# First context block loaded ahead of the value weights, identity transposes at the beginning, and new instruction orders in a gated cross-attention kernel

**Trace summary.** The page is one execution under the profiler, slowest core; times in us unless marked ns, Lnnn a source line. Parts: engine busy times, 40 slices in busy tenths (PEclk is TensorE's granted clock), DMA queues, the critical chain, the costliest instruction groups (busy, mean ns, idle before and its releaser), DMA issues.

```text
span 391.1 us, 7257 instructions; the slowest of 8 cores (388.0 to 391.1 us)
## 1 busy us (share of the span) xinstructions
PE 371.1 (95%) x2055; PEld 317.4 (81%) x2055; DVE 284.6 (73%) x433; ACT 229.8 (59%) x389; POOL 264.1 (68%) x203
## 2 busy tenths in 40 slices
PE   0899999999999999999999999999999999989986
PEld 0899698868988898978988888887988889858772
DVE  1676669866886459876887459876898379989852
ACT  2466547952876418853776519754676538868610
POOL 0204807787579937798489837799397938999901
PEclk9999999999999999999999999999999999999999
DMA  6953021023400051012300052012300030080000
GB/s 171 315 203 109 28 107 28 1 55 109 134 2 2 2 214 28 1 55 108 115 22 2 0 175 69 3 54 71 146 28 2 1 109 2 7 292 1 3 0 28
DMA packets 7207, 27.38 MB, mean 70 GB/s; under 512 B 1152, under 2 KB 2176, under 8 KB 4992
## 3 DMA queue, kind: packets, MB, share of 16 engines
q1 hardware_dynamic: 7168, 26.92, 20.7%
HBM read 26.65 MB, written 0.26 MB: 69 GB/s over the span
## 4 chain that ended last, share of the span: by engine, by line
PE 86%; DVE 4%; issue 3%; ACT 3%; DMA 2%; SPq 1%; POOL 0%; DVEq 0%; ACTq 0%; POOLq 0%
PE psum L1197 28%; PE psum L1198 26%; PE psum L1199 26%; PE psum L1246 4%; DMA x_in<-in_x 2%; DVE running_max L828 1%; PE psum L1529 1%; ACT pT_hi L550 1%; ACT scoresT L511 1%; ACT scoresT L534 1%; SPq L301 0%; POOL pT_lo L389 0%; PE psum L1524 0%; DVE v_lo L816 0%; DVE acc L889 0%
## 5 line engine op out<-in xcount | busy, mean ns | idle before, releaser
L389 POOL TENSOR_TENSOR pT_lo<-scoresT,pT_hi 128x512 fp32r<-128x512 f32 (+1 forms) x104 | 132.4, 1298 | 60.7 <-ACT pT_hi L550 60.6
L511 ACT ACTIVATE scoresT<-psum 128x512 f32<-128x512 f32 (+1 forms) x104 | 60.7, 596 | 33.7 <-PE psum L1199 23.7
L828 DVE TENSOR_TENSOR running_max<-psum,running_max 128x512 f32<-128x512 f32 (+1 forms) x88 | 60.4, 687 | 23.2 <-ACT scoresT L511 19.2
L550 ACT ACTIVATE pT_hi<-scoresT 128x512 fp32r<-128x512 f32 (+1 forms) x104 | 62.1, 625 | 10.2 <-PE psum L1199 8.6
L840 DVE TENSOR_TENSOR scoresT<-scoresT,psum 128x1024 f32<-128x1024 f32 (+1 forms) x64 | 62.0, 1011 | 6.7 <-PE psum L1246 6.7
L856 DVE TENSOR_TENSOR psum<-psum,scoresT 128x512 f32<-128x512 f32 x88 | 61.1, 694 | 5.0 <-DVE psum L856 0.5
L534 ACT ACTIVATE scoresT<-scoresT 128x1024 f32<-128x1024 f32 (+1 forms) x64 | 56.5, 895 | 9.6 <-DVE scoresT L840 9.3
L1197 PE MATMUL psum<-wv_hi,ctx_lo 128*128 128x256 f32 (+1 forms) x208 | 59.5, 286 | 0.5 <-DVE wv_lo L927 0.5
L1199 PE MATMUL psum<-wv_hi,ctx_hi 128*128 128x256 f32 (+1 forms) x208 | 58.8, 283 | 0.0
L1198 PE MATMUL psum<-wv_lo,ctx_hi 128*128 128x256 f32 (+1 forms) x208 | 58.8, 283 | 0.0
L1197 PE MATMUL psum<-ctx_hi,wk_lo 128*128 128x384 f32 (+1 forms) x128 | 46.9, 367 | 10.7 <-DVE ctx_lo L788 10.3
(11 more groups left out here) (142 smaller groups left out, 709.1 us busy)
## 6 DMA issues: line engine op xcount, KB each, us to landing
wq_raw<-in_Wq SPq DMA_DIRECT2D x8, 1024.0 KB, 5.2
wo_raw<-in_Wo SPq DMA_DIRECT2D x7, 1024.0 KB, 5.2
wk_raw<-in_Wk SPq DMA_DIRECT2D x8, 256.0 KB, 2.6
wv_raw<-in_Wv SPq DMA_DIRECT2D x4, 512.0 KB, 3.6
ctx_raw<-in_ctxT SPq DMA_DIRECT2D x4, 384.0 KB, 10.6
last_wo_raw<-in_Wo SPq DMA_DIRECT2D x1, 1024.0 KB, 7.0
WbT<-in_WbT SPq DMA_DIRECT2D x1, 1024.0 KB, 9.2
ctx_raw<-in_ctxT SPq DMA_DIRECT2D x2, 449.0 KB, 13.1
```

Source lines behind the costliest of these rows:

```text
L389: pool.tensor_tensor(lo[0:n, :], sT[0:n, kt, :], f32(hi[0:n, :]), ALU.subtract)\
L511: act.activation(sT[0:n, kt, :], bank(kt % S_RING)[0:n, :], ACT.Copy).then_inc(s_ev, 1)
L550: act.activation(p_slot(g, kt)[0][0:n, :], sT[0:n, kt, :], ACT.Copy).then_inc(p_hi_s, 1)
L828: dve.tensor_tensor(rmax[0:n, :], bank(kt % S_RING)[0:n, :], so_far, ALU.max).then_inc(mx_s, 1)
```

**Timings so far.**

| what | us |
|---|---|
| median of three runs (range) | 392.49 (391.25 to 392.76) |
| the profiled execution: its time; span of its slowest core | 392.68; 391.1 |
| busy in the span: TensorE, VectorE, GpSimd, ScalarE | 371.1, 284.6, 264.1, 229.8 |
| TensorE's longest waits: for the first `ctx_lo`; for the first `wv_lo` | 10.3; 0.5 |
| TensorE's waits from 30 to 372 us: for `running_max` (L828, 8 times); (L1246, once); for `pT_lo` | 2.8; 0.6; 0.3 |
| first key weights: high part on ScalarE, low part on VectorE | 0.63; 0.69 |
| a quarter of the first context block: high, low part | 0.52; 0.56 |
| an eviction of scores on ScalarE and the `running_max` behind it, as the chain of waits has them | 0.61; 0.69 to 0.71 |
| data moved from 0 to 8 us and from 8 to 10 us | 155 GB/s; 243 GB/s |

**Task.**

```python
# x [4, 256, 512], ctx [4, 1601, 512]; 32 query heads, 8 key/value heads, head size 128, all float32
h = layernorm(x)
q = (h @ Wq + bq).reshape(4, 256, 8, 4, 128)
k, v = split(ctx @ Wkv + bkv, 2)                 # each reshaped to [4, 1601, 8, 128]
scores = einsum('blkgd,bmkd->bkglm', q, k) / sqrt(128)
o = einsum('bkglm,bmkd->blkgd', softmax(scores), v).reshape(4, 256, 4096)
x = x + tanh(g_xattn) * (o @ Wo + bo)
# then a gated feed-forward part: base layer plus top-2 of 8 low-rank experts
x = x + tanh(g_ffn) * ffn(layernorm(x))
```

**Change tried.** The loads of the context go in two halves for each chunk (before: four for the first, two for the others). The first chunk stands ahead of the value weights, and x behind the first half of the second chunk. TensorE begins with 36 transposes of the identity, as soon as GpSimd has written it. ScalarE's first instruction, a copy of one column that stood there for its function table, moves behind the first query weights, so the first activation is that of the first context part; the key weights follow it. The orders of the prologue on ScalarE, VectorE and TensorE are new, and so are those of GpSimd, ScalarE, VectorE and TensorE in the loops over groups and behind them. What is computed does not change. The core of the diff:

```diff
+CTX_LOADS = 2
...
-            ks, (at, width, n) = ctx_part(c, i)[0], CHUNKS[c]
+            ks, (at, width, n) = slice(i * DC // CTX_LOADS, (i + 1) * DC // CTX_LOADS), CHUNKS[c]
...
         sp.dma_start(wk_raw[:, :, :], Wk[0]).then_inc(wk_ld, 16)
-        sp.dma_start(wv_raw[:, :, :], Wv[0]).then_inc(wv_ld, 16)
         for c in range(NCH):
-            for i in range(CTX_PARTS[c]):
+            for i in range(CTX_LOADS):
                 load_ctx(c, i)
+                if (c, i) == (1, 0):
+                    sp.dma_start(xin[:, :], x).then_inc(x_ld, 16)
             if c == 0:
+                sp.dma_start(wv_raw[:, :, :], Wv[0]).then_inc(wv_ld, 16)
                 sp.dma_start(biases[:, :], biases_d).then_inc(bias_ld, 16)
-                sp.dma_start(xin[:, :], x).then_inc(x_ld, 16)
...
# ScalarE, prologue (new order; before it began with load_function_table, first_wk_hi, ctx_hi 0 and 1)
+        ctx_hi(*CTX_UNITS[0])
+        first_wk_hi()
+        for i in range(1, 4):
+            ctx_hi(*CTX_UNITS[i])
+        for i in range(0, 2):
+            first_wv_hi(i)
+        k_hi(0, 0)
+        ctx_hi(*CTX_UNITS[4])
+        v_hi(0, 0)
+        ctx_hi(*CTX_UNITS[5])
+        x_hi()
+        for i in range(0, 4):
+            first_wq_hi(i)
+        v_hi(0, 1)
+        k_hi(0, 1)
         load_function_table()
...
# VectorE, prologue
         first_wk_lo()
         for i in range(0, 4):
             ctx_lo(*CTX_UNITS[i])
+        for i in range(0, 2):
+            first_wv_lo(i)
         x_stats()
         x_mean_var()
         x_var_eps()
-        for i in range(0, 2):
-            first_wv_lo(i)
+        ctx_lo(*CTX_UNITS[4])
         x_normalised()
...
# TensorE, prologue
+        pe.wait_ge(id_rdy, 2)
+        keep_warm(36)
+
         keys(0, 0)
-        for kt in range(0, 2):
+        for kt in range(0, 3):
             value_tile(0, kt)
         x_transposes()
-        for kt in range(2, 5):
+        keys(0, 1)
+        for kt in range(3, 6):
             value_tile(0, kt)
-        keys(0, 1)
         query(0)
-        value_tile(0, 5)
+        keys(0, 2)
         query_transposes(0)
-        keys(0, 2)
-        value_tile(0, 6)
+        for kt in range(6, 8):
+            value_tile(0, kt)
         for kt in range(0, 4):
             scores(0, kt)
         keys(0, 3)
-        for kt in range(4, 11):
-            scores(0, kt)
-        value_tile(0, 7)
-        for kt in range(11, 13):
+        for kt in range(4, 13):
             scores(0, kt)
...
# TensorE, the beginning of the even groups, as one example of the loops
                 max_spread(g)
-                keys(g + 1, 1)
                 query_transposes(g + 1)
-                for c in range(2, 4):
+                for c in range(1, 4):
                     keys(g + 1, c)
-                for kt in range(0, 2):
+                value_tile((g + 1) // 2, 8)
+                values(g, 0)
+                scores(g + 1, 0)
+                for kt in range(9, 12):
+                    value_tile((g + 1) // 2, kt)
+                for kt in range(1, 5):
+                    values(g, kt)
+                for kt in range(1, 3):
                     scores(g + 1, kt)
...
```

More of the change, by code:

```diff
@@ L181, in build @@
     x_ld = sem("x_loaded")
-    ctx_ld = [[sem(f"ctx_chunk{c}_part{i}_loaded") for i in range(CTX_PARTS[c])]
+    ctx_ld = [[sem(f"ctx_chunk{c}_half{i}_loaded") for i in range(CTX_LOADS)]
               for c in range(NCH)]
@@ L421, in _ @@
                 split_wo(g, 0)
-                for kt in range(0, 3):
+                for kt in range(0, 4):
                     p_lo(g, kt)
                 split_wo(g, 1)
-                for kt in range(3, 13):
+                for kt in range(4, 13):
                     p_lo(g, kt)
                 split_wq(g + 2, 0)
+                split_wv(g // 2 + 1)
                 split_wk(g + 2)
                 split_wq(g + 2, 1)
-                split_wv(g // 2 + 1)
             else:
-                for kt in range(0, 5):
+                for kt in range(0, 7):
+                    p_lo(g, kt)
+                split_wq(g + 2, 0)
+                for kt in range(7, 12):
                     p_lo(g, kt)
                 split_wo(g, 0)
-                for kt in range(5, 8):
-                    p_lo(g, kt)
                 split_wk(g + 2)
+                p_lo(g, 12)
                 split_wo(g, 1)
-                for kt in range(8, 13):
-                    p_lo(g, kt)
-                for i in range(0, 2):
-                    split_wq(g + 2, i)
+                split_wq(g + 2, 1)
         g = KVH - 2
-        for kt in range(0, 2):
[L446 to L451, removed]
+        p_lo(g, 0)
+        for i in range(0, 2):
+            split_wo(g, i)
+        for kt in range(1, 13):
             p_lo(g, kt)
@@ L470, in ctx_hi @@
             ks, n = ctx_part(c, i)[0], CHUNKS[c][2]
-            act.wait_ge(ctx_ld[c][i], 16)
+            act.wait_ge(ctx_ld[c][i * CTX_LOADS // CTX_PARTS[c]], 16)
             act.activation(ctx_block(ctx[0], c)[:, ks, 0:n], ctx_block(ctx_raw, c)[:, ks, 0:n], ACT.Copy)\
@@ L580, in _ @@
-        for i in range(0, 2):
+        for i in range(6, 8):
             ctx_hi(*CTX_UNITS[i])
-        first_wv_hi(0)
-        for i in range(2, 4):
-            ctx_hi(*CTX_UNITS[i])
[L585 to L602, removed]
-        k_hi(0, 2)
[L604 to L608, removed]
+        q_copy(0)
+        tanh_gates()
+        v_hi(0, 2)
+        q_hi(0)
+        for i in range(8, 10):
+            ctx_hi(*CTX_UNITS[i])
+        k_hi(0, 2)
+        for kt in range(0, 3):
             evict(0, kt)
         v_hi(0, 3)
-        evict(0, 12)
+        evict(0, 3)
@@ L613, in _ @@
+        k_hi(0, 3)
+        for kt in range(4, 13):
+            evict(0, kt)
         for g in range(KVH - 2):
             if g % 2 == 0:
+                q_copy(g + 1)
                 k_hi(g + 1, 0)
-                q_copy(g + 1)
-                for b in range(0, 2):
-                    exp(g, b)
+                exp(g, 0)
+                k_hi(g + 1, 1)
+                exp(g, 1)
                 p_hi(g, 0)
-                k_hi(g + 1, 1)
                 q_hi(g + 1)
                 k_hi(g + 1, 2)
-                exp(g, 2)
@@ L624, in _ @@
-                for kt in range(1, 4):
-                    p_hi(g, kt)
[L626 to L630, removed]
-                v_hi((g + 1) // 2, 4)
-                for kt in range(0, 2):
-                    evict(g + 1, kt)
[L634 to L647, removed]
+                p_hi(g, 1)
+                for b in range(2, 4):
+                    exp(g, b)
+                p_hi(g, 2)
+                k_hi(g + 1, 3)
+                for kt in range(3, 5):
+                    p_hi(g, kt)
@@ new lines, in _ @@
+                v_hi((g + 1) // 2, 4)
+                evict(g + 1, 0)
+                for b in range(4, 6):
+                    exp(g, b)
+                for kt in range(5, 8):
+                    p_hi(g, kt)
+                v_hi((g + 1) // 2, 5)
+                exp(g, 6)
+                evict(g + 1, 1)
+                for kt in range(8, 10):
+                    p_hi(g, kt)
+                v_hi((g + 1) // 2, 6)
+                exp(g, 7)
+                p_hi(g, 10)
+                for kt in range(2, 4):
+                    evict(g + 1, kt)
@@ L648, in _ @@
                 for kt in range(11, 13):
                     p_hi(g, kt)
-                evict(g + 1, 6)
+                for kt in range(4, 7):
+                    evict(g + 1, kt)
                 inverse_rows(g)
@@ L656, in _ @@
             else:
+                exp(g, 0)
                 k_hi(g + 1, 0)
-                exp(g, 0)
+                p_hi(g, 0)
+                exp(g, 1)
+                p_hi(g, 1)
                 q_copy(g + 1)
-                exp(g, 1)
-                p_hi(g, 0)
                 exp(g, 2)
+                p_hi(g, 2)
                 k_hi(g + 1, 1)
                 q_hi(g + 1)
-                p_hi(g, 1)
+                exp(g, 3)
                 k_hi(g + 1, 2)
[L667 to L670, removed]
+                p_hi(g, 3)
+                for b in range(4, 6):
+                    exp(g, b)
+                for kt in range(4, 9):
                     p_hi(g, kt)
@@ L673, in _ @@
                     evict(g + 1, kt)
+                p_hi(g, 9)
+                exp(g, 6)
+                p_hi(g, 10)
+                evict(g + 1, 2)
                 k_hi(g + 1, 3)
-                exp(g, 4)
-                p_hi(g, 6)
-                for kt in range(2, 4):
+                for kt in range(3, 6):
                     evict(g + 1, kt)
-                exp(g, 5)
+                p_hi(g, 11)
                 v_hi((g + 1) // 2, 0)
[L681 to L686, removed]
-                v_hi((g + 1) // 2, 1)
[L688 to L693, removed]
+                exp(g, 7)
+                for kt in range(6, 10):
+                    evict(g + 1, kt)
```

(265 more changed lines are left out.)

33 lines of the change are left out of this document (12 added, 21 removed).

**Effect.** About level: a run takes 0.38% less time than it did.

The kernel after took 390.99 us (median), the kernel before beside it 392.31 us: a ratio of 0.9962, 95% interval 0.9945 to 0.9979. The change gains 1.3 us by the medians and 1.5 us by the ratio, where 3.8 us was forecast. The profiled execution of the kernel after took 392.17 us; its slowest core spans 390.6 us.

A forecast was written before the change was run, and what follows sets the result against it. TensorE was taken to set the time, busy 371.1 of 391.1 us. From 392.5 us, 3.5 us for the first products and 0.3 us for the new orders came off: 388.7 us, range 386.3 to 391.0.

The forecast's parts named there:

- the new orders: New instruction orders in all groups: little to win, TensorE's waits after 30 us under 4 us; counted 0 to 1 us, 0.3 in the sum.
- The step that failed: TensorE's start: 36 identity transposes from near 1.8 us give the slow time, ending near 9.7 us, ahead of the data.
- The data's time: First context load: by the bytes it lands near 6.8 us instead of 8.76 us; key weights' split ends at 10.5 us.
- The table load: ScalarE's function table, 1.28 us, seems to wait for the context, so the start comes no earlier than 10.31 us.
- The 3.5 us for the slow products: TensorE's first products: of 4.2 us of key and 3.8 us of value products at slow pace, about 3.5 us go.
- The slower way: At seven group changes TensorE waits for one more eviction and maximum: 9.1 us back, about 398 us; slower given 0.06.

**Why the prediction was partly right and its size wrong.**

Faster was right, but 1.3 to 1.5 us were measured where 3.8 us were forecast: 3.5 us from the first products, which run at a slow pace after TensorE's long wait at the beginning, and 0.3 us from the new orders. The measured 0.4% lies within the 0.5% that I had given a chance of 0.14.

**The main cause.** The change holds two gains of about 2 us each, and a loss on the slowest core eats about 2.4 us of their sum. With the new loops alone the kernel took 390.33 us (ratio 0.9954); with the new prologue, 56 transposes and the old loops 390.29 us (0.9950); with both 388.50 us (0.9900), 1.8 us below either. The change as made took 390.99 us (0.9962), because its 36 transposes end too early for some cores, whose clock falls before or just after their first products. The difference to 56 transposes is 0.0062 of 392.4 us, 2.4 us (2.0 us by the means of the executions, 390.6 and 388.6 us). With no transposes at all the kernel took 390.87 us: the 36 gave the launch nothing, and without transposes the new prologue is no faster than the old one (390.87 against 390.33 us, both with the new loops).

**The step that failed** was that 36 transposes of the identity use up TensorE's slow time before the data is there, so that the first products run fast: they were to "end near 9.7 us, ahead of the data", and I took it that the slow time is over once it is spent. They ended at 7.3 to 8.9 us, and a wait between them and the products, which the sum did not have, brought the slow pace back. The step held where the data came soon after: on core 0 of the profiled execution the transposes ended at 8.91 us, the first product started at 9.23 us and the products came 0.18 us apart. It failed where they did not: on core 1 they ended at 8.58 us, the first product started at 11.54 us, the granted clock stood at 0.50 from 11 to 17 us, and the products came 0.32 us apart. Waits of 3.0, 3.4 and 4.0 us were followed by a fall on three cores; a wait of 2.9 us on a fourth was not. The length of the wait alone does not decide it: with the same prologue and the old loops, one core's clock fell in a wait of 2.86 us and another's held through 2.98 us. With 56 transposes a core whose data landed just as late, and whose first product started at 11.54 us too, had waited 0.44 us, kept the clock at 1.00 and spanned 386.8 us for 390.6 us.

The Trainium skill, page "TensorE: Matmul & The Clock Gate", Part 1, says that the throttled state is the default and that activity releases it. The traces agree: products that follow no work start at the slow pace, and those that follow the transposes closely start at the fast one.

**The data's time was taken as one number.** I had put the landing of the first context half at 6.8 us by the bytes and the first product at 10.5 us. The trace has two kinds of core: on four the half landed at 5.0 to 5.3 us and the product started at 8.9 to 9.3 us, on four it landed at 7.1 to 7.6 us and the product started at 11.1 to 11.5 us. The mean is near 10.2 us, but the time is set by the slowest core, not by the mean. Of each pair 0-1, 2-3, 4-5, 6-7 one core was early and one late.

**The table load was priced rightly and its effect was not seen.** The load of ScalarE's function table waits for the context, as forecast: 1.28 us on the chain from the landing to the first product. I counted it as a start that comes no earlier; in fact it also lengthens the wait in which the clock falls. With the load put back at the front alone the kernel took 388.64 us (0.9897), and no core showed a low clock. The Trainium skill, page "ScalarE: Activation LUTs", section "What ACT_TABLE_LOAD costs", gives about 1283 ns for the load; the trace has the same 1.28 us.

**The 3.5 us for the slow products were read on one core.** They came from the slowest core of the kernel before, whose slow pace lasted 8.5 us; read from the starts of the products, it lasted 3.2 to 6.6 us on the other seven. The first matmuls of the loops over groups (group 1's queries) started there at 48.77 us, on the other seven cores at 45.4 to 47.3 us. Where the clock held in the kernel after they start near 45.1 us: 3.7 us earlier than on that core, and 1.6 us earlier than the mean of the eight.

**The new orders were priced too low.** I gave them 0.3 us, because TensorE's listed waits after 30 us came to 3.7 us and little of that seemed in reach. With the new loops alone the part from group 1's queries to the last product took 336.4 to 336.7 us for 338.0 to 338.2 us, 1.3 to 1.8 us less, and the kernel 1.8 to 2.0 us less. The listed waits for the running maximum (L828 before, L813 there) did not move, 2.7 us on core 6 of both kernels. On that core TensorE's idle time in this part fell from 5.2 to 4.8 us and its recorded busy time, for the same 1852 matmuls, from 332.8 to 331.9 us: most of the gain is matmuls that follow one another more closely, and the list of waits does not show it. Which of the new orders does it was not tried.

**The slower way did not come.** I had feared that at each of seven group changes TensorE would wait for one more eviction of scores and the maximum behind it, 9.1 us in all. It does not: the waits for the maximum are those of the kernel before. One new wait did appear, for the inverse of the row sums (L850): 1.5 us on cores 0 and 3 of the profiled execution of the change, 0.5 us on its other six cores and on all eight with the new loops alone.

The predicted 388.7 us, then, is close to what the change gives with the clock held (388.5 and 388.6 us), but not by the terms of the sum: it had too much for the prologue and too little for the loops.

**What stays open.** The prologue of after with the old loops took 391.02 us (0.9959), no more than the change with the new ones, although the new loops are worth 2 us elsewhere. The slowest core's clock fell far less often there (0.991 or less in 1 of 5 executions, against 4 of 11); that this hides the gain is, with so few, an explanation and not a measurement. By the means of the executions the new loops do gain there, 0.7 us (391.3 to 390.6 us).

The kernel's time is more than the span of its longest core: by 2.3 us on average in the 24 executions of the kernel before that stood beside the experiments, by 1.5 to 1.6 us in every execution compared of the change, with 36 transposes or 56. So 0.5 to 0.8 us of the experiments' gains over the kernel before lie in no core's span, and where they come from is open: the new loops alone, a gain of 1.8 to 2.0 us, shorten the longest span by 1.1 us (389.9 to 388.8 us on average). The 36 and the 56 transposes differ in the longest spans themselves, 389.0 and 387.0 us on average.

Why the cores of a pair get their data 2 us apart was not tried.

**What to carry to other kernels.**

Work that is put in only to raise the clock must last until the latest core's data is there, not until the mean one's: compare its end with the first real product on every core, and read the granted clock there, because what one core in eight loses, here about 1% (390.6 against 386.0 us), the launch loses. Look at the chain between the landing and the first product for one-time costs, here a table load of 1.28 us that had slipped behind the data. And judge a rewritten order of instructions by the time from one fixed product to another on all cores; the list of waits showed none of this gain.

**What the runs showed of the hardware that was not expected.**

The granted clock reads 1.00 in the kernel before and in the kernel without transposes while the first products come at about half the pace, 0.32 us apart where they otherwise come 0.18 us apart; in these traces only a fall after fast work shows in that column. The trace's record of the clock begins with its first rise, at 18.9 us on the profiled core of the kernel before, where the products speed up. At the beginning the pace has to be read from the distance of the starts.

Transposes of the identity raise the pace by themselves, and not at the same moment on each core. The stretches of core 2 in the kernel after (length, TensorE busy with matmuls in brackets, granted clock, DMA share, GB/s):

```profile
2.00:4.00 2.00, 2.00 (x10) 1.00 0.89 225
4.00:6.00 2.00, 2.00 (x18) 1.00 0.92 166
```

10 transposes in the first 2 us, 18 in the next; on core 0 it is 10 and 12. So the same 36 transposes end anywhere from 7.3 to 8.9 us, and the core on which they are first to speed up is the first to run out of them.

The moment and the length of the fall vary as well. Core 4 of the kernel after began its products at the fast pace after a wait of 3.4 us (0.18 us apart) and fell only behind 12 us; core 1 had fallen while it waited. The clock then stayed low for nearly 7 us on core 1 and for about 3.4 us on cores 2 and 4.
